# Two ternary feed-forward layers: bf16 weights, activations in three bf16 parts, and the second products interleaved with the first

### Which function is being tuned?

```python
def ternary(w, group):                      # second of the four layers (L1), groups of 64 weights
    wb = w.astype(bfloat16); wg = wb.reshape(-1, group)
    scale = clip(mean(abs(wg), axis=-1, keepdims=True), 1e-08, None)
    q = clip(round(wg / scale), -1.0, 1.0)
    qs = (q * scale).reshape(w.shape).astype(w.dtype)
    return w + stop_gradient(qs - w)

def L1_ffn(x, W_fc, W_proj):
    h = einsum('bsd,hd->bsh', x, ternary(W_fc, 64))
    h = square(relu(h))
    hn = h * rsqrt(mean(square(h), axis=-1, keepdims=True) + eps)
    return einsum('bsh,dh->bsd', hn, ternary(W_proj, 64))

def L2_ffn(x, w1, b1, w2, b2):
    def absmean_quant(w):
        scale = mean(abs(w))
        return sign(w) * (abs(w) >= scale * 0.7)
    h = gelu(einsum('bsd,fd->bsf', x, absmean_quant(w1)) + b1, approximate=False)
    return einsum('bsf,df->bsd', h, absmean_quant(w2)) + b2

x = x + L1_ffn(layernorm(x), L1_ffn_W_fc, L1_ffn_W_proj)
x = x + L2_ffn(layernorm(x), L2_ffn_w1, L2_ffn_b1, L2_ffn_w2, L2_ffn_b2)
```

### What does the change do?

Both layers hold their ternary weights as bf16. Each f32 activation is split into three bf16 parts (the value rounded to bf16, the rounded rest, and the rest of that), so each f32 product becomes three bf16 products into the same bank. For the normalised input, ScalarE makes parts 1 and 2 and GpSimd the differences, pair of tiles by pair of tiles, before the first up. For the hidden activations, ScalarE makes parts 1 and 2 of each unit and VectorE the two differences, through rings of three buffers. The downs of a chunk are placed after units 3, 5 and 7 of the next chunk's ups instead of behind all eight. In `forward1` the two f32 passes that form w + (qs - w) are left out and the bf16 qs is turned instead, by plain bf16 products with an identity; the sum of squares is made in halves of 64 tokens and no longer starts its own accumulation; w takes the place of the buffer of squares. In `forward2` the raw f32 weights are loaded into a buffer of their own.

```diff
+BITS = 3
+RING = 3
+UP_BANKS = 4
+DOWN_BANK = 4
+
+
 class FeedForward:
 
 
-    def __init__(self, core, ctx, layer):
-        self.ps, self.x, self.xnT = core.ps, core.x, core.xnT
-        self.w1T = core.sb(ctx, layer + "_w1T", [P, DC, FF])
-        self.w2T = core.sb(ctx, layer + "_w2T", [P, FC, D])
-        self.hT = core.sb(ctx, layer + "_hT", [P, 2, FC, CH])
+    def __init__(self, core, ctx, layer, n):
+        self.ps, self.x, self.xnT, self.n = core.ps, core.x, core.xnT, n
+        self.w1T = core.sb(ctx, layer + "_w1T", [P, DC, FF], BF16)
+        self.w2T = core.sb(ctx, layer + "_w2T", [P, FC, D], BF16)
+        self.xpart = core.sb(ctx, layer + "_xpart", [P, BITS, DC, TOK], BF16)
+        self.h = core.sb(ctx, layer + "_h", [P, RING, CH])
+        self.rest = core.sb(ctx, layer + "_rest", [P, RING, CH])
+        self.hpart = core.sb(ctx, layer + "_hpart", [P, BITS, 2, FC, CH], BF16)
...
+def split_scalar(act, f):
+
+    for g in range(PAIRS):
+        at = f.pair(g)
+        act.wait_ge(f.n.xnT_ready, g + 1)
+        act.activation(f.xpart[:, 0, :, at], f.xnT[:, :, at], ACT.Copy).then_inc(f.x1_ready, 1)
+        if g >= 1:
+            act.wait_ge(f.xrest_ready, g)
+            act.activation(f.xpart[:, 1, :, f.pair(g - 1)], f.xnT[:, :, f.pair(g - 1)], ACT.Copy).then_inc(f.x2_ready, 1)
+    act.wait_ge(f.xrest_ready, PAIRS)
+    act.activation(f.xpart[:, 1, :, f.pair(PAIRS - 1)], f.xnT[:, :, f.pair(PAIRS - 1)], ACT.Copy).then_inc(f.x2_ready, 1)
+
+
+def split_pool(pool, f):
+
+    def last(g):
+        at = f.pair(g)
+        pool.wait_ge(f.x2_ready, g + 1)
+        pool.tensor_tensor(f.xpart[:, 2, :, at], f.xnT[:, :, at], f.xpart[:, 1, :, at], ALU.subtract).then_inc(f.x3_ready, 1)
+
+    for g in range(PAIRS):
+        at = f.pair(g)
+        pool.wait_ge(f.x1_ready, g + 1)
+        pool.tensor_tensor(f.xnT[:, :, at], f.xnT[:, :, at], f.xpart[:, 0, :, at], ALU.subtract).then_inc(f.xrest_ready, 1)
+        if g >= 1:
+            last(g - 1)
+    last(PAIRS - 1)
+
+
+def first_part(act, f, s):
+
+    ch, m = s // FC, s % FC
+    if ch >= 2:
+        act.wait_ge(f.down_done, (ch - 1) * TPC)
+    act.activation(f.hpart[:, 0, ch % 2, m, :], f.h[:, s % RING, :], ACT.Copy).then_inc(f.h1_ready, 1)
+
+
+def second_part(act, f, s):
+
+    ch, m = s // FC, s % FC
+    act.wait_ge(f.rest_ready, s + 1)
+    act.activation(f.hpart[:, 1, ch % 2, m, :], f.rest[:, s % RING, :], ACT.Copy).then_inc(f.h2_ready, 1)
+
+
+def rest_of(dve, f, s):
+
+    ch, m = s // FC, s % FC
+    dve.wait_ge(f.h1_ready, s + 1)
+    if s >= RING:
+        dve.wait_ge(f.h3_ready, s - RING + 1)
+    dve.tensor_tensor(f.rest[:, s % RING, :], f.h[:, s % RING, :], f.hpart[:, 0, ch % 2, m, :],
+                      ALU.subtract).then_inc(f.rest_ready, 1)
+
+
+def third_part(dve, f, s):
+
+    ch, m = s // FC, s % FC
+    dve.wait_ge(f.h2_ready, s + 1)
+    dve.tensor_tensor(f.hpart[:, 2, ch % 2, m, :], f.rest[:, s % RING, :], f.hpart[:, 1, ch % 2, m, :],
+                      ALU.subtract).then_inc(f.h3_ready, 1)
+
+
+def downs_after(m):
+
+    return {3: [0], 5: [1], 7: [2, 3]}.get(m, [])
 
 
 def forward_tensor(pe, f, extra=None):
 
-    def up(ch):
+    def up(ch, m):
+        s = ch * FC + m
+        if s >= UP_BANKS:
+            pe.wait_ge(f.up_read, s - UP_BANKS + 1)
+        for c in range(DC):
+            for b in range(BITS):
+                mm = pe.matmul(f.ps[:, s % UP_BANKS, :], f.w1T[:, c, m * P:(m + 1) * P],
+                               f.xpart[:, b, c, ch * CH:(ch + 1) * CH], start=c == 0 and b == 0,
+                               stop=c == DC - 1 and b == BITS - 1)
+        mm.then_inc(f.up_done, 1)
+
+    def down(ch, t):
+        pe.wait_ge(f.h3_ready, (ch + 1) * FC)
+        d = ch * TPC + t
+        if d >= 2:
+            pe.wait_ge(f.res_ready, d - 1)
         for m in range(FC):
-            s = ch * FC + m
-            if s >= UP_BANKS:
-                pe.wait_ge(f.h_ready, s - UP_BANKS + 1)
-            for c in range(DC):
-                mm = pe.matmul(f.ps[:, s % UP_BANKS, :], f.w1T[:, c, m * P:(m + 1) * P],
-                               f.xnT[:, c, ch * CH:(ch + 1) * CH], start=c == 0, stop=c == DC - 1)
-            mm.then_inc(f.up_done, 1)
-
-    def down(ch):
-        pe.wait_ge(f.h_ready, (ch + 1) * FC)
-        for t in range(TPC):
-            d = ch * TPC + t
-            if d >= 2:
-                pe.wait_ge(f.res_ready, d - 1)
-            for m in range(FC):
-                mm = pe.matmul(f.ps[:, DOWN_BANK + d % 2, 0:D], f.hT[:, ch % 2, m, t * P:(t + 1) * P],
-                               f.w2T[:, m, :], start=m == 0, stop=m == FC - 1)
-            if extra is not None:
-                mm = extra(pe, ch, t, d)
-            mm.then_inc(f.down_done, 1)
+            for b in range(BITS):
+                mm = pe.matmul(f.ps[:, DOWN_BANK + d % 2, 0:D], f.hpart[:, b, ch % 2, m, t * P:(t + 1) * P],
+                               f.w2T[:, m, :], start=m == 0 and b == 0, stop=m == FC - 1 and b == BITS - 1)
+        if extra is not None:
+            mm = extra(pe, ch, t, d)
+        mm.then_inc(f.down_done, 1)
 
     for ch in range(NCH):
-        up(ch)
-        if ch >= 1:
-            down(ch - 1)
-    down(NCH - 1)
+        pe.wait_ge(f.x3_ready, 2 * (ch + 1))
+        for m in range(FC):
+            up(ch, m)
+            if ch >= 1:
+                for t in downs_after(m):
+                    down(ch - 1, t)
+    for t in range(TPC):
+        down(NCH - 1, t)
...
+        sq = sb("f1_sq", [P, 2, FC, CH])
+        w = sq[:, 0, :, :].rearrange("p m (k e) -> p (m k) e", e=GROUP)
...
-            flat = w[:, mat * HALF:(mat + 1) * HALF, :].rearrange("p g e -> p (g e)")
+            flat = q[:, mat * HALF:(mat + 1) * HALF, :].rearrange("p g e -> p (g e)")
...
+                split_pool(pool, f)
                 for s in range(NCH * FC):
                     ch, m = s // FC, s % FC
-                    pool.wait_ge(f.h_ready, s + 1)
+                    pool.wait_ge(h_ready, s + 1)
                     if ch >= 2:
                         pool.wait_ge(f.down_done, (ch - 1) * TPC)
-                    pool.tensor_tensor(sq[:, ch % 2, m, :], f.hT[:, ch % 2, m, :], f.hT[:, ch % 2, m, :],
+                    pool.tensor_tensor(sq[:, ch % 2, m, :], f.h[:, s % RING, :], f.h[:, s % RING, :],
                                        ALU.mult).then_inc(sq_ready, 1)
...
-                        turn = pe.transpose(ps[:, g % 2, i * P:(i + 1) * P], block_of(*turns[4 * g + i]), ident[:, :])
+                        turn = pe.matmul(ps[:, g % 2, i * P:(i + 1) * P], block_of(*turns[4 * g + i]), core.identb[:, :],
+                                         start=i == 0, stop=i == 3, skip_group_check=True)
                     turn.then_inc(wturn_done, 1)
                 pe.wait_ge(f.weights_ready, len(turns) // 4)
-                pe.wait_ge(n.xnT_ready, PAIRS)
                 pe.wait_ge(ones_ready, 2)
 
                 def sum_squares(pe, ch, t, d):
                     pe.wait_ge(sq_ready, (ch + 1) * FC)
                     for m in range(FC):
-                        mm = pe.matmul(ps[:, DOWN_BANK + d % 2, D:D + 1], sq[:, ch % 2, m, t * P:(t + 1) * P],
-                                       ones[:, :], start=m == 0, stop=m == FC - 1)
+                        for k in range(2):
+                            at = t * P + k * (P // 2)
+                            mm = pe.matmul(ps[k * (P // 2):(k + 1) * (P // 2), DOWN_BANK + d % 2, D:D + 1],
+                                           sq[:, ch % 2, m, at:at + P // 2], ones[:, :], start=False,
+                                           stop=m == FC - 1, skip_group_check=True)
                     return mm
...
+                split_scalar(act, f)
...
-                        act.wait_ge(f.h_ready, s - 1)
-                    act.activation(relu[:, s % 2, :], ps[:, s % UP_BANKS, :], ACT.Relu).then_inc(relu_ready, 1)
-                root(NCH - 1)
+                        act.wait_ge(h_ready, s - 1)
+                    act.activation(relu[:, s % 2, :], ps[:, s % UP_BANKS, :], ACT.Relu).then_inc(f.up_read, 1)
+                    if s >= 1:
+                        act.wait_ge(h_ready, s)
+                        first_part(act, f, s - 1)
+                    if s >= 2:
+                        second_part(act, f, s - 2)
+                    if s >= FC:
+                        for t in downs_after(s % FC):
+                            root(s // FC - 1, t)
+                act.wait_ge(h_ready, NCH * FC)
+                first_part(act, f, NCH * FC - 1)
+                second_part(act, f, NCH * FC - 2)
+                second_part(act, f, NCH * FC - 1)
+                for t in range(TPC):
+                    root(NCH - 1, t)
...
-                flat = f.hT[:, :, :, :].rearrange("p a m k -> p (a m k)")[:, 0:NG * GROUP]
-                flat = flat.rearrange("p (g e) -> p g e", g=NG)
```

(144 more changed lines are left out.)

15 lines of the change are left out of this document (5 added, 10 removed).

### What does the profiler show before the change?

One profiled execution on the slowest core, in us unless ns is written; L12 is line 12 of the kernel. 1 busy time (PEld: TensorE's weight loads), 2 busy tenths in 40 slices (PEclk: granted clock), 3 DMA queues, 4 the chain that ended last, 5 costly groups with the idle time before them and its releaser, 6 DMA issues. The chain is left out here.

```text
span 2433.5 us, 38258 instructions
## 1 busy us (share of the span) xinstructions
PE 1807.6 (74%) x14281; PEld 1271.1 (52%) x14281; DVE 1325.4 (54%) x3460; ACT 643.3 (26%) x1198; POOL 739.9 (30%) x1025
## 2 busy tenths in 40 slices
PE   4699999987995546662996878888875895955652
PEld 2344444665773235552575657777753464534542
DVE  4476677241223599998314267777777404463222
ACT  2145655322221433331211111111121211433220
POOL 4211111022005146660310044444410002026884
PEclk9789999988997879996997955555567896868897
DMA  3701020073322112211001800000000000076856
GB/s 102 153 10 48 7 53 2 1 272 106 101 63 82 35 49 73 79 52 35 1 1 34 142 2 2 2 2 2 2 1 26 12 1 24 1 200 145 179 94 154
DMA packets 113233, 142.94 MB, mean 59 GB/s; under 512 B 36663, under 2 KB 93532, under 8 KB 112924
## 3 DMA queue, kind: packets, MB, share of 16 engines
q1 hardware_dynamic: 95516, 111.13, 16.4%
q0 software_dynamic: 15360, 27.28, 5.5%
q10 hardware_dynamic: 2176, 2.10, 0.3%
HBM read 97.42 MB, written 43.02 MB: 58 GB/s over the span
## 5 line engine op out<-in xcount | busy, mean ns | idle before, releaser
L577 DVE TENSOR_REDUCE a_negmax<-ps 128x1 f32<-128x512 f32 (+3 forms) x384 | 207.3, 555 | 82.9 <-PE ps L408 37.6
L1228 POOL TENSOR_TENSOR s_drive<-s_size,s_b_wide 128x1024 f32<-128x1024 f32 x64 | 150.6, 2354 | 138.2 <-DVE s_h L1383 70.9
L543 ACT ACTIVATE a_prob<-ps 128x1024 f32<-128x1024 f32 (+1 forms) x192 | 155.3, 810 | 109.9 <-PE ps L438 71.5
L1283 PE MATMUL ps<-ident,s_part 128*128 128x128 f32 x1024 | 130.3, 281 | 64.9 <-DVE s_part L1391 64.9
L1283 PEld LDWEIGHTS ps<-ident,s_part 128*128 128x128 f32 x1024 | 124.2, 195 | 75.5 <-DVE s_part L1391 70.8
L1383 DVE TENSOR_TENSOR_SCAN s_h<-ps,s_drive 128x1024 f32<-128x1024 f32 x64 | 146.6, 2290 | 2.6 <-POOL s_drive L1228 2.6
L97 PE MATMUL ps<-ident,xn 128*128 128x128 f32 x224 | 45.8, 370 | 119.9 <-DVE xn L84 118.3
L405 PE MATMUL ps<-a_k_stack,a_q_stack 96*128 96x512 bf16 (+3 forms) x384 | 131.0, 344 | 4.6 <-DVE a_negmax L577 2.8
L1427 PE MATMUL ps<-xnT,f_w1T 128*128 128x512 f32 x256 | 115.7, 613 | 11.6 <-DVE f_w2T L2414 7.6
L1438 PE MATMUL ps<-f_w2T,f_hT 128*128 128x256 f32 x512 | 116.7, 386 | 5.2 <-DVE f_hT L1620 5.2
L1979 PE MATMUL ps<-t_g,t_k_tok 128*64 128x8 f32 x1024 | 65.8, 255 | 69.2 <-DVE t_g L2273 69.2
(11 more groups left out here) (462 smaller groups left out, 4119.5 us busy)
## 6 DMA issues: line engine op xcount, KB each, us to landing
s_b_wide<-s_b_rows SPq DMA_DIRECT2D x32, 512.0 KB, 3.7
m_w_gu<-L_ffn_gate_up SPq DMA_DIRECT2D x64, 192.0 KB, 3.3
a_parts<-a_part SPq DMA_DIRECT2D x48, 128.0 KB, 2.0
a_q_stack<-a_parts SPq DMA_DIRECT2D x96, 64.0 KB, 3.0
a_k_stack<-a_parts SPq DMA_DIRECT2D x96, 64.0 KB, 3.1
m_w_d<-L_ffn_down SPq DMA_DIRECT2D x64, 96.0 KB, 3.9
m_w<-L_ffn_w13T SPq DMA_DIRECT2D x2, 2728.0 KB
m_xe_rows<-m_zeros SPq DMA_DIRECT2D x13, 384.0 KB, 5.7
```

The lines of the kernel that those rows point to most:

```text
L543: act.activation(prob[:, s % 2, i % 2 * 2:i % 2 * 2 + 2, q0:CH], ps[:, bank:bank + 2, q0:CH], ACT.Exp).then_inc(exp_ready, 1)
L577: dve.tensor_reduce(negmax[:, g % 2, r, h, i:i + 1], ps[:, PIECE_BANK + every % 2, 0:w], AX.X, ALU.max, negate=True).then_inc(max_ready, 1)
L1228: pool.tensor_tensor(drive[:, s % 2, :], dtx[:, c, span(i)], b_wide[:, i % WIDE, :], ALU.mult).then_inc(drive_ready, 1)
L1283: mm = pe.matmul(y_at(t, s % DC), part[:, s % 2, t * P:(t + 1) * P], ident[:, :], start=False, stop=s % PER_B >= PER_B - DC, skip_group_ch ...
```

### How fast was the old version?

| what | value |
|---|---|
| time, median of 3 (lowest to highest) | 2439.85 us (2439.01 to 2442.27) |
| time of the profiled execution, its span | 2435.73 us, 2433.5 us |
| PE, DVE, ACT, POOL busy over the span | 74%, 54%, 26%, 30% |
| mean granted TensorE clock over the span | 0.818 |
| granted clock, 1120 to 1156 us (`forward1`, weights being quantised) | 0.57 |
| granted clock, 1156 to 1184, 1184 to 1206, 1206 to 1242 us | 1.00, 1.00, 1.00 |
| granted clock, 1242 to 1278, 1278 to 1305 us | 0.91, 0.87 |
| PE idle before the products of `forward1` from 1183 us on, ended by VectorE's squares | 3.3 us before ups, 5.2 us before downs |
| one ReLU (ScalarE, 128x512 f32), one copy of xnT out of PSUM | 0.60 us, 0.60 us |
| one GELU (ScalarE, 128x512 f32) | 0.69 us |
| granted clock, 1900 to 1935 us, 1935 to 2006 us (`forward2`) | 0.89, 1.00 |
| VectorE: last copy of xn done, weights of `forward2` ready | 1892.5 us, 1904.9 us |
| last copy of xnT on ScalarE in `forward2` ends | 1895.8 us |
| `forward1` products: first starts, last ends | 1156.1 us, 1309.0 us |
| `forward2` products: first starts, last ends | 1905.0 us, 2016.8 us |

### What did the forecast say?

The prediction took TensorE to bound both layers where the change acts. Savings of 24 us in the first layer's products, 3 before them and 12 in the second layer sum to 39 us, so 2401 us, range 2382 to 2420.

### What happened to the run time?

Run time went down by 1.5%.

The changed kernel takes 2403.94 us (median of 4, 2400.94 to 2405.83) against 2439.97 us for the kernel before on the same chip: the ratio is 0.985, with a 95% interval of 0.9833 to 0.9867. The 2401 us forecast is 3 us off. The profiled execution took 2404.03 us, with a span of 2402.2 us.

A forecast was written before the change was run, and what follows sets the result against it.

The forecast's parts named there:

- Three bf16 products for one f32 product: Products of both layers: three bf16 parts cost 0.64 us where f32 costs 0.86; 64 ups fall from 55 to 41 us.
- The sum of squares: After each down tile's products in the first layer: left at 1.9 us a tile.
- The first chunk at VectorE's pace: First layer, chunk without downs: about 2.7 us a unit against 1.3 us of TensorE, some 21 to 23 us.
- Chunks two to four: First layer: TensorE sets their time, 10.2 + 4 x 4.5 = 28.5 us each against 24 on VectorE.
- the last downs: End of the first layer: 18 us, with which its products take about 129 us instead of 153, 24 saved.
- The start of the first layer: Before the first up: two f32 passes left out save 8.9 us, about 6 is given back, 3 saved.
- the 6 us given back: Before the first layer's first up: GpSimd's sixteen differences run beside the quantising and cost about 6 us.
- The second layer: GELUs wait for the splitting, first chunk takes 16 us at ScalarE's pace; products end near 2005 us, 12 saved.
- The sum: Whole kernel: savings of 24 + 3 + 12 = 39 us, giving 2401 us.
- The way to slower: Both layers: a unit's six steps run one after the other in all chunks, about 2495 us; slower given 0.04.

### Why was the prediction right in its time, and where its steps missed?

**The main cause.** The kernel fell from 2439.97 to 2403.94 us (ratio 0.985, 0.9833 to 0.9867). Two parts of the change brought nearly all of that. The first is the placing of the downs between the ups, together with the two f32 passes over the weights that are left out: the kernel before with these alone, its products still f32, took 2415.96 us, 23 us of the 36. Of these, 10.4 lie ahead of the first product of the first layer and 11.8 in its products, where TensorE's waits before ups and downs went. The second is the halved sums of squares: the changed kernel with its sums put back to full width took 2414.49 us, 10.5 more, 8.7 of them in the first layer.

The bf16 parts, which most of the code serves, brought almost nothing net. The two kernels just named differ by them alone, and 2414.49 and 2415.96 us cannot be told apart (by the two layers in the profiles it is 4.5 us). The parts save 20.0 us of products (5.6 in the first layer, 14.4 in the second) and give 15.5 back ahead of the products, where GpSimd's splitting of the input and VectorE's quantising of the weights hold each other up. In the first layer they save so little because the first chunk runs at VectorE's pace (its first down comes 28.7 us after the first up in the one kernel, 22.9 in the other) and TensorE waits between the chunks.

**Three bf16 products for one f32 product.** The prediction took 0.64 us for 0.86, hence 10.2 us for eight ups and 2.6 for a down tile. Measured: 10.4 us instead of 13.9, and 2.73 us instead of 3.54 until the sum of squares. The price was right.

**The sum of squares.** The prediction left it at 1.9 us a tile. In halves of 64 columns it takes 1.03 us where it took 1.70 in full width. Put back to full width alone, it made the first layer 8.7 us longer and the kernel 2414.49 us. This term was mis-sized by nearly 0.9 us on 16 tiles, 14 us. A weight load and its product follow each other every 0.106 us in full width (16 in 1.70 us) and every 0.032 us in half width (32 in 1.03 us), less than half, so loads of half the columns do not explain it alone. The Trainium skill says in "TensorE: Matmul & The Clock Gate", section "Part 3: Packing small matmuls — row/col tiling", that products which fill only part of the array can be given a place in it and then run at the same time. The trace fits that, by these times.

**The first chunk at VectorE's pace.** The forecast was about 2.7 us a unit, because GpSimd's square slows one pass; the unit takes 2.65 us: two passes of 0.68 us and one of 1.52, overlapping slightly. The forecast gave the chunk 21 to 23 us. The first down comes 28.9 us after the first up, but TensorE does four ups of the next chunk meanwhile, which it need not do later (5.2 us); counted so the chunk costs 23.7.

**Chunks two to four.** The forecast was 28.5 us each, bound by TensorE without waits, 18 for the last downs, and 129 us instead of 153 for all products of the first layer. These terms do not give 129: 21 to 23, three times 28.5 and 18 are 125 to 127. Measured from the first product to the end of the last, the way the 153 is counted, it is 127.2 us, so the stage came out right; but by luck, for its terms were off both ways. The first downs of the chunks follow each other in 29.07, 29.45 and, with four ups between instead of eight, 23.34 us. TensorE's own work in a whole chunk is about 25.4 us, 3 less than forecast, and the last downs take 15.0 us at the full clock instead of 18, since the sums are shorter. Against that stand three waits that were left out (2.23, 2.23 and 3.07 us) and three tiles at a lower clock (4.08, 4.46 and 4.11 us instead of 2.78), 11.8 us in all. The waits are not VectorE's throughput: that of 2.23 us stayed when TensorE was given 2.7 us more to do in a chunk. They come from the order of VectorE's and ScalarE's steps: the last two units of a chunk are finished behind the next chunk's units 0 and 1, and those wait for an up behind two downs. With the two units finished first, and all else as it is, the chunks took 25.4 us, the first layer 168.2 us instead of 180.5, the kernel 2390.96 us. Leaving GpSimd's squares out, which shortens the steps in question, gave nearly the same 2391.52 us.

**The start of the first layer.** The forecast was 8.9 us saved by the two f32 passes and about 6 given back, 3 in all. Measured: 0.16 us. The saving was there: in the f32 kernel without the two passes, its weights turned in bf16, the first product came 10.4 us earlier. All of it was given back. VectorE's remaining passes took 7 us more (four of them 0.8 to 1.0 us each more, and four instructions on 64 columns about 1.1 us each where they took 0.2), and then ScalarE could not turn to the transposed weights until its last copy of the input's parts, which waited for GpSimd: TensorE stood still for 3.3 us behind its first turned weights, 3 us more than before. The step that failed is the 6 us given back: VectorE alone lost 7, and the chain through GpSimd and ScalarE was not counted. With GpSimd's differences left out, and the waits for them, the first product came 41.1 us after the norm instead of 51.4. The Trainium skill says in "SBUF — State Buffer", section "Who interferes with whom", that a VectorE instruction with two SBUF inputs contends with a GpSimd instruction that reads SBUF, that the shared pair of ports is an exclusive lock, and that a tensor_reduce does not contend on this chip. The trace agrees: GpSimd's difference takes 5.33 us beside a VectorE pass of two inputs that took 4.42 us undisturbed, and 1.15 beside the reduction, which keeps its 4.42.

**The second layer.** The forecast was 12 us; 7.3 came. The step that failed is again the start. The forecast left the first up at its old place, 24.8 us behind the norm, and started the GELUs 20 us after the last copy of the transposed input. The first up came 4.4 us later, the first GELU 25.5 us after that copy, and the sixteen bias additions, which stand ahead of the first `rest_of`, took 15.04 us instead of 5.44. The first down came 29.3 us after the first up; with GpSimd's differences left out it came after 20.4 and the layer took 115.8 us instead of 130.6. That ScalarE paces the first chunk was right: at 1.75 us a unit (0.67 + 0.63 + 0.61 us, overlapping slightly), 17.3 us from the first GELU to the first down against 20 forecast. The rest was forecast at 67 us and took 70.8. There is a wait of 1.12 us before the last downs, and the first tile ran at a lower clock (4.35 us instead of 2.78, granted 0.62).

**The sum.** Forecast were 27 us in the first layer and 12 in the second. The profiles show 25.8 and 7.3, with 2.0 lost in the attention, and the spans differ by 31.3 us. That the medians differ by 36.0, near the 39 forecast, is in part chance: the profiled execution of the kernel before was 4.2 us faster than its median.

**The way to slower** that the prediction named, the six steps of a unit one after the other in all chunks, did not come: in the first chunk VectorE's passes follow one another without a gap. Something like it came only at the seams between chunks.

**What stays open.** The unchanged attention between the layers is 2 us longer in the profile, and 3.6 longer in the one with f32 products; no run was made for it. The order of the downs and the two f32 passes were not tried apart; the profile tells them apart by place only. No run had f32 products together with the halved sums. The price of the placing alone is known only with the residual additions that moved with it: with all four downs behind the eight ups the kernel took 2419.13 us, 15 more. Why the granted clock fell behind one wait of 2.23 us and not behind the next is not known.

### What carries over to other kernels?

When a matrix engine's work is cut, look next at the seams: a pipeline that lags by one or two units finishes the last units of a block behind the first of the next, and if the next block's first unit waits for the consumer of this one, every seam costs a wait and at times a tile at a lower clock; here finishing them at the seam made the layer 12.3 us and the kernel 13 us shorter, more than the bf16 parts brought. Before a costly part of a change is kept, take the cheap parts that came with it and measure them alone: here the order, two passes left out and sums in halves make up nearly all of the 36 us. Work moved to an idle GpSimd is not free where VectorE streams two-input passes: compare both engines' durations with their undisturbed ones, and follow what stands behind GpSimd as well (here the kernel was 26 us shorter with sixteen passes of 1.15 us, and the waits for them, left out in each of two layers). When a total comes out right, still check each term against the trace.

### What was not expected of the hardware?

- A short VectorE instruction pays as much as a long one: on 64 columns 1.06 to 1.13 us instead of 0.18 to 0.20, while GpSimd's differences of 1.15 us ran beside it. A GpSimd difference between long VectorE passes takes as long as one of them, 5.33 us, so GpSimd did one instruction for each of VectorE's.
- Two half-width f32 sums (weights of 64 columns, for the two halves of the output partitions) take less than one of full width: 1.03 us against 1.70 for eight hidden blocks.
- A wait of 2.23 us on TensorE was followed by a tile of 4.46 us instead of 2.78, at a granted clock of 0.61. The next wait of 2.23 us, one chunk later, was followed by one of 2.79 at 1.00, so the length of the wait alone does not decide it.
